# Gate rows and edge placement of a graph network: value parts, degrees, record loads and slot marks rearranged

**Profiler page.** How to read it: one execution, slowest core, us unless ns; L and a number is a source line. 1 busy time by engine, 2 the same in 40 slices (tenths; PEclk the granted TensorE clock), 3 DMA queues, 4 the chain that set the end, 5 groups by cost and what they waited for, 6 DMA issues and landing times. The chain is left out here.

```text
span 9844.7 us, 371308 instructions
## 1 busy us (share of the span) xinstructions
PE 7980.4 (81%) x155927; PEld 7389.6 (75%) x155927; DVE 6211.9 (63%) x15995; ACT 5111.6 (52%) x15184; POOL 6248.3 (63%) x7484
## 2 busy tenths in 40 slices
PE   6566666666628888888779997999799979997999
PEld 6455555555527777777669987999699969996999
DVE  6455555555537777777677776777677767775111
ACT  0122222222227777777657785778577857773000
POOL 0477878777736666666557784888578847882000
PEclk9677777777759999999879997999799979997999
DMA  8412121211115555555446653666366626663665
GB/s 351 174 43 48 43 48 43 47 46 45 38 59 180 179 178 179 176 174 175 136 150 216 217 195 125 216 218 215 106 217 218 222 96 217 219 218 141 253 250 212
DMA packets 691356, 1546.28 MB, mean 157 GB/s; under 512 B 152061, under 2 KB 455461, under 8 KB 672540
## 3 DMA queue, kind: packets, MB, share of 16 engines
q1 hardware_dynamic: 587283, 1446.12, 42.5%
q0 software_dynamic: 102400, 76.26, 3.8%
HBM read 1102.83 MB, written 417.48 MB: 154 GB/s over the span
## 5 line engine op out<-in xcount | busy, mean ns | idle before, releaser
L773 POOL DMA_INDIRECT edge_records<-rec_out,slot_i x1600 | 1941.8, 1214 | 821.4 <-issue 821.4
L1778 ACT ACTIVATE vals<-carry_h,weight 128x49 f32<-128x49 f32 x9604 | 2325.3, 329 | 6.3
L1615 PE MATMUL psum<-TT,hd_t 128*128 128x97 bf16 x28812 | 1523.9, 209 | 142.2 <-DMA hs_t<-one_hots 102.9
L1615 PEld LDWEIGHTS psum<-TT,hd_t 128*128 128x128 fp8e4 x28812 | 1363.1, 98 | 156.5 <-issue 152.8
L1823 POOL TENSOR_TENSOR vals<-vals 128x343 f32<-128x343 f32 x1372 | 1044.5, 761 | 92.7
L716 ACT COPY one_bsT<-psum 49x500 f32<-49x500 f32 x400 | 208.2, 569 | 1656.1 <-PE psum L699 1097.0
L1818 POOL TENSOR_TENSOR vals<-vals 128x343 f32<-128x343 f32 x1372 | 1044.4, 761 | 4.7 <-ACT vals L1778 4.7
L695 PE MATMUL psum<-ident,key 125*125 125x125 bf16 x1600 | 353.9, 309 | 821.9 <-DVE base L747 763.0
L1618 PE MATMUL psum<-ts,hs_t 128*128 128x49 bf16 x28812 | 978.3, 185 | 34.7 <-issue 33.9
L1683 DVE SCALAR_TENSOR_TENSOR xks<-recs,psum 128x343 f32<-128x343 f32 x1372 | 696.7, 508 | 438.7 <-PE psum L1618 423.2
L695 PEld LDWEIGHTS psum<-ident,key 125*125 125x125 bf16 x1600 | 323.0, 217 | 849.5 <-issue 849.5
(11 more groups left out here) (338 smaller groups left out, 18380.7 us busy)
## 6 DMA issues: line engine op xcount, KB each, us to landing
AJ<-adjacency SPq DMA_DIRECT2D x35, 5488.0 KB, 16.8
recs<-attributes SPq DMA_DIRECT2D x196, 686.0 KB, 5.7
hs<-one_hots SPq DMA_DIRECT2D x392, 336.0 KB, 3.0
one_hots<-hots SPq DMA_DIRECT2D x343, 336.0 KB, 5.2
edge_records<-HA SPq DMA_DIRECT2D x49, 2278.5 KB, 49.2
recs_g<-edge_records SPq DMA_DIRECT2D x49, 2278.5 KB, 9.7
recs<-attributes SPq DMA_DIRECT2D x196, 514.5 KB, 3.6
hd_t<-one_hots SPq DMA_DIRECT2D x196, 448.0 KB, 4.5
```

Of the source, the lines that this page charges most:

```text
L773: e.indirect_dma_start(REC[:, :], bass.IndirectOffsetOnAxis(ap=slot_i[:, i % 4, s:s + 1], axis=0), rec_out[:, (i // 2) % 4, s, i % 2, :], ...
L1615: e.matmul(D(g, c), hd_t[:, p, g, c, :], TD[:, k, g * GC + c, :], start=k == 0, stop=k == 2)
L1778: last = e.activation(vals[:, c, 0, :], carry_h[:, par(back), c, :], ACT.Copy, scale=weight[:, par(back), c:c + 1])
```

**Timings so far.**

| what | value |
|---|---|
| timed, median of 3 | 9830.28 us |
| profiled execution, span | 9844.7 us |
| TensorE matmul busy over the span | 7980.4 us (81%) |
| VectorE busy | 6211.9 us (63%) |
| ScalarE busy | 5111.6 us (52%) |
| GpSimd busy | 6248.3 us (63%) |
| gate pass, stretch 3500 to 4000 us: TensorE / VectorE / ScalarE / GpSimd busy | 433.39 / 362.00 / 391.17 / 345.95 us |
| the same stretch, granted TensorE clock | 0.97 |
| a one-hot of 128x896 on VectorE in the gate pass (L1311), mean of 343 | 1092 ns |
| placement, stretch 1000 to 2000 us: TensorE / VectorE / ScalarE / GpSimd busy | 685.08 / 573.48 / 226.41 / 799.72 us |

**Reference program.**

```python
gate = jax.nn.silu(edge_attr @ F1W + F1b) @ F2W + F2b
ei = emb[atom_z[src]]
ej = emb[atom_z[dst]]
gate = gate + (ei * (ej @ adapt)).sum(-1, keepdims=True)
msg = gate * h[dst] * (cw * mj)[:, None]
agg = jax.ops.segment_sum(msg, src, num_segments=N)
tot = jnp.clip(jax.ops.segment_sum(mj, src, num_segments=N), 1e-08, None)
...
row = jnp.concatenate([edge_index[0], loops])
col = jnp.concatenate([edge_index[1], loops])
deg = jax.ops.segment_sum(jnp.ones(row.shape, x.dtype), col, num_segments=n)
```

**Change tried.** Each value keeps three 32-bit words. The three bf16 parts are read in place as the upper halves of these words, so the casts on ScalarE and VectorE and their tile go; GpSimd's two differences stay. The counting of target degrees leaves the gate rows and enters the placement steps: a one-hot of 128 columns and an addition on VectorE, and eight matmuls on TensorE, for each step. Records are loaded once for each group and not once for each row. VectorE's marking of slots is spread over three stages, and the row's sum is added later in the stage. The degree count of the extra chunks is gone too. The diff is cut to its core.

```diff
@@ placement: degrees counted here @@
+            iota_1 = sb(st, "iota_1", [EP, P])
+            hot_lo = sb(st, "hot_lo", [EP, 2, NS, P], BF16)
...
+                deg_ps = bank(4)[:, NS * NB:(NS + 1) * NB]
...
                         for s in range(NS):
                             e.matmul(hist_ps[0:NB, s * NB:(s + 1) * NB], one_bs[:, i % 2, s, :], one_bd[:, i % 2, s, :], start=True, stop=True)
+                        for s in range(NS):
+                            e.matmul(deg_ps, hot_lo[:, i % 2, s, :], one_bd[:, i % 2, s, :], start=s == 0, stop=s == NS - 1)
...
+                    iota128 = iota_1[:, :].unsqueeze(1).broadcast_to([EP, NS, P])
...
                         e.tensor_tensor(one_bs[:, i % 2], iota49, bsv, ALU.is_equal)
+                        e.tensor_tensor(hot_lo[:, i % 2], iota128, fields_s[:, :, i, 1:2].broadcast_to([EP, NS, P]), ALU.is_equal)
...
+                        e.tensor_tensor(DEG[:, :], DEG[:, :], deg_ps, ALU.add)
@@ gate rows: values and their parts @@
-                vals_g = sb(s2, "vals_g", [P, 4, GC, KW])
-                vals3_g = sb(s2, "vals3_g", [P, 4, GC, 3, KW], BF16)
+                vals_g = sb(s2, "vals_g", [P, 4, GC, 3, KW])
...
+                vals_high = (vals_g[:, :, :, :, :].rearrange("p r c k w -> p (r c k w)").bitcast(BF16)
+                             .rearrange("p (r c k w t) -> p r c k w t", r=4, c=GC, k=3, t=2)[:, :, :, :, :, 1])
...
@@ sync: records loaded per group, between the stores of the row before @@
+                    for g in range(NG):
+                        if now:
+                            of_row(recs_loaded[g], 16, back=1)
+                            of_row(gate_made, g + 1, back=2)
...
+                            e.dma_start(recs_g[:, p, cols(g), :].rearrange("p c w -> p (c w)"),
+                                        rec_rows[sl(b), :, g * GC * RW:(g + 1) * GC * RW].rearrange("o p w -> (o p) w")).then_inc(recs_loaded[g].sem, 16)
...
@@ tensor @@
-                        for c in range(GC):
-                            e.matmul(counts[:, of(k) * GC + c:of(k) * GC + c + 1], hots_dst[:, of(k), c, :], ones8[:, :], start=True, stop=True)
...
-                            last = e.matmul(total, hots[:, of(k), 2, c, :], vals3_g[:, ring(k), c, :, :].rearrange("p k w -> p (k w)"),
+                            last = e.matmul(total, hots[:, of(k), 2, c, :], vals_high[:, ring(k), c, :, :],
...
@@ vector @@
                     def make_hot_dst(k):
-                        until(ranked, k - NG)
+                        until(adj_made, k - NG)
...
-                        until(third_part, k - 4)
-                        e.tensor_tensor(vals_g[:, ring(k), :, :], gates[:, :, :], nodes, ALU.mult).then_inc(nodes_taken.sem, 1)
-
-                    def second(k):
-                        until(first_rest, k)
-                        e.tensor_copy(vals3_g[:, ring(k), :, 1, :], vals_g[:, ring(k), :, :]).then_inc(second_part.sem, 1)
+                        until(scattered_g, k - 4)
+                        e.tensor_tensor(vals_g[:, ring(k), :, 0, :], gates[:, :, :], nodes, ALU.mult).then_inc(nodes_taken.sem, 1)
...
-                            e.tensor_tensor(DEG[:, :], DEG[:, :], counts, ALU.add)
...
+                    def mark_filled(k):
...
+                            e.tensor_tensor(slots_g[:, 0], slot, counted[:, 0:NB].unsqueeze(2).broadcast_to([P, NB, KS]), ALU.is_equal).then_inc(slots_begun.sem, 1)
...
+                    def mark_empty(k):
...
+                    def keep_row(k):
...
-                    stages([(6, add_row), (4, take_ranks), (4, make_values), (3, pair_up), (0, make_hot_src), (4, second), (0, make_hot_dst)])
+                    stages([(6, add_row), (4, make_values), (3, pair_up), (0, make_hot_src), (3, take_ranks), (6, keep_row), (0, make_hot_dst), (4, mark_filled), (5, mark_empty)])
@@ scalar @@
-                    def first(k):
-                        until(nodes_taken, k)
-                        until(scattered_g, k - 4)
-                        e.copy(vals3_g[:, ring(k), :, 0, :], vals_g[:, ring(k), :, :]).then_inc(first_part.sem, 1)
...
-                    stages([(1, take_hot(0, src_flipped, src_taken)), (2, take_same), (4, first), (1, take_hot(1, dst_flipped, dst_taken)),
+                    stages([(1, take_hot(0, src_flipped, src_taken)), (2, take_same), (1, take_hot(1, dst_flipped, dst_taken)),
@@ gpsimd @@
-                        e.tensor_tensor(vals_g[:, ring(k), :, :], vals_g[:, ring(k), :, :], vals3_g[:, ring(k), :, 0, :], ALU.subtract).then_inc(first_rest.sem, 1)
+                        until(nodes_taken, k)
+                        e.tensor_tensor(vals_g[:, ring(k), :, 1, :], vals_g[:, ring(k), :, 0, :], vals_high[:, ring(k), :, 0, :], ALU.subtract).then_inc(first_rest.sem, 1)
...
-                        e.tensor_tensor(vals3_g[:, ring(k), :, 2, :], vals_g[:, ring(k), :, :], vals3_g[:, ring(k), :, 1, :], ALU.subtract).then_inc(third_part.sem, 1)
+                        until(first_rest, k)
+                        e.tensor_tensor(vals_g[:, ring(k), :, 2, :], vals_g[:, ring(k), :, 1, :], vals_high[:, ring(k), :, 1, :], ALU.subtract).then_inc(third_part.sem, 1)
```

More of the change, by code:

```diff
@@ L135, in build @@
         adj_taken = Rows("gate_adjacency_taken", NG, "scalar")
-        first_part = Rows("gate_first_part", NG, "scalar")
-        second_part = Rows("gate_second_part", NG, "vector")
         same_made = Rows("gate_same_made", NG, "tensor")
@@ L141, in build @@
         ranks_taken = Rows("gate_ranks_taken", 1, "vector")
+        slots_begun = Rows("gate_slots_begun", 1, "vector")
         slots_made = Rows("gate_slots_made", 1, "vector")
-        recs_loaded = Rows("gate_records_loaded", 16, "sync")
+        recs_loaded = [Rows(f"gate_records_loaded_{g}", 16, "sync") for g in range(NG)]
         slots_stored = Rows("gate_slots_stored", 16, "sync")
@@ L528, in count_cells @@
                 groups = ET // HG
+                serial([v(lambda e: e.tensor_copy(iota_1[:, :], iota_f[0:EP, :]))])
                 if name == "vector":
+                    e.wait_ge(order, count[0])
                     e.tensor_scalar(iota_f[:, :], iota_f[:, :], 1.0, None, ALU.subtract).then_inc(s_hdve, 1)
@@ L1134, in gate_values @@
                 ]
[L1136 to L1140, removed]
             def plain_chunk(j):
@@ L1187, in gate_row @@
                 nodes = bank(5)[:, 0:GC * KW].rearrange("p (c w) -> p c w", c=GC)
-                counts = bank(6)[:, 0:NB]
-                ranks = bank(6)[:, NB:2 * NB]
-                repeats = bank(6)[:, 2 * NB:3 * NB]
+                ranks = bank(6)[:, 0:NB]
+                repeats = bank(6)[:, NB:2 * NB]
+                vals_high = (vals_g[:, :, :, :, :].rearrange("p r c k w -> p (r c k w)").bitcast(BF16)
+                             .rearrange("p (r c k w t) -> p r c k w t", r=4, c=GC, k=3, t=2)[:, :, :, :, :, 1])
                 total = bank(7)[:, 0:3 * KW]
@@ L1206, in gate_row @@
                 if name == "sync":
[L1207 to L1217, removed]
+                    for g in range(NG):
+                        if now:
+                            of_row(recs_loaded[g], 16, back=1)
+                            of_row(gate_made, g + 1, back=2)
+                            of_row(hot_src, g + 1, back=2)
+                            of_row(hot_dst, g + 1, back=2)
+                            of_row(att_copied, g + 1, back=2)
+                            e.dma_start(recs_g[:, p, cols(g), :].rearrange("p c w -> p (c w)"),
+                                        rec_rows[sl(b), :, g * GC * RW:(g + 1) * GC * RW].rearrange("o p w -> (o p) w")).then_inc(recs_loaded[g].sem, 16)
+                        if then:
                             of_row(att_copied, g + 1, back=1)
@@ L1307, in make_hot_src @@
                     def make_hot_src(k):
-                        until_row(recs_loaded, k, 16)
+                        until_row(recs_loaded[of(k)], k, 16)
                         until(scattered_g, k - NG)
@@ L1340, in take_ranks @@
                             until(ranked, k)
-                            e.tensor_tensor(DEG[:, :], DEG[:, :], counts, ALU.add)
-                            e.tensor_scalar(counted[:, :], bank(6)[:, NB:3 * NB], 1.0, None, ALU.add).then_inc(ranks_taken.sem, 1)
+                            e.tensor_scalar(counted[:, :], bank(6)[:, 0:2 * NB], 1.0, None, ALU.add).then_inc(ranks_taken.sem, 1)
+                    slot = iota_f[:, 0:KS].unsqueeze(1).broadcast_to([P, NB, KS])
+                    def mark_filled(k):
+                        if of(k) == NG - 1:
                             until_row(ranks_taken, k)
                             of_row(slots_stored, 16, back=2)
-                            slot = iota_f[:, 0:KS].unsqueeze(1).broadcast_to([P, NB, KS])
-                            e.tensor_tensor(slots_g[:, 0], slot, counted[:, 0:NB].unsqueeze(2).broadcast_to([P, NB, KS]), ALU.is_equal)
```

(14 more changed lines are left out.)

**Forecast.** The prediction took the GpSimd-VectorE loop to bound the gate pass and GpSimd's transfers to pace the placement. Sum: 9830 - 160 (gate pass) + 5 (slowed GpSimd) = 9675 us, likely 9645 to 9725.

**Effect.** Run time went down by 0.67%.

The changed kernel takes 9764.41 us (median of 4 runs, 9753.11 to 9776.88), beside 9833.64 us for the kernel before (median of 4, one run more than above): a ratio of 0.9933, 95% interval 0.9918 to 0.9947; the medians lie 69 us apart. The profiled executions span 9844.7 us before and 9775.1 us after, 69.6 us less. Faster, as forecast, but by less than half of what was forecast.

What follows compares the result with a forecast made beforehand.

Steps and rivals of the forecast that it cites:

- VectorE's extra writes: Placement: VectorE's added writes would slow GpSimd, for which 5 us were allowed.
- VectorE's slack in the placement: Placement: VectorE waits 4.9 us a step for transfers, so the new one-hot and addition, some 1.4 us a step, fit.
- The danger named for the other side: Placement: ranks must precede the next transfers, so 200 x 1.4 = 280 us is added, about 9950 us; slower: 0.03.
- The gate pass's size: Gate pass: a row falls from 40.2 us by 3.3 us, over 49 rows 160 us.
- the loop of ScalarE and TensorE: Gate pass: adjacency, attributes, source one-hot, then transposition, scatter, lookups; keeps 5.22 us a group, 36.5 us a row.
- The gate pass's cause: Gate pass: without VectorE's cast the differences no longer stand between groups' gates; up to 3.7 us a row less.
- the loop of GpSimd and VectorE: Gate pass: gates, first difference, VectorE's cast, one-hots, values, pair sums, next gates; 5.31 us a group before.
- work done once a row: Gate pass: adds 40.2 - 7 x 5.31 = 3.0 us a row to the GpSimd and VectorE groups.
- The casts' place: Gate pass: ScalarE's cast and TensorE's seven count matmuls lie in gaps, so removing them leaves 5.22 us a group.

**Why the prediction missed the time.**

The main cause of the measured outcome: the gate pass got 142.6 us shorter, and the placement gave 61.0 us of it back, because the new one-hot on VectorE holds up GpSimd's transfers. With that one-hot reading one input from PSUM, and all else as changed, the placement's transfers fell from a mean of 1252 to 1203 ns and the placement took 2410.7 us; with the one-hot reading both from SBUF it took 2483.4 us on the same chip. The kernel then ran at 0.9832 of the kernel before, and not at 0.9933, though 73 us are only some 0.007 of that; the rest lies in stages that the edit doesn't touch.

- **The step that failed.** The prediction allowed 5 us for GpSimd slowed in the placement "by VectorE's extra writes". The term was mis-sized twelvefold: it measured 61.0 us, of which the transfers' own durations make 60.7 us (2002.5 against 1941.8 us). The mechanism was named wrongly too: the one-hot writes the same tile in SBUF in both forms, and moving one of its two inputs to PSUM ended the delay. With the one-hot made and never used, the placement was as long as in the changed kernel (72 us longer than in its neighbours on that chip). The sign was in the trace of the kernel before: of 1600 transfers those that started beside VectorE's block one-hots took up to 1.6 us, nearly all others 1.19 us. The new one-hot of 1229 ns met 187 transfers at a mean of 1676 ns. Those that start after it end about 1.06 us after its end, so a longer one-hot delays more of them, and each for longer. Two transfers of the kernel before, the second beside its target block one-hot:

```profile
...
1513.07 1.19 POOL L773 DMA_INDIRECT edge_records<-rec_out,slot_i  x1 [0.30 <-issue]
...
1514.51 0.56 DVE L729 TENSOR_TENSOR hot_bd<-iota_f,bd_f 125x392 bf16<-125x392 f32 x1
1514.57 1.57 POOL L773 DMA_INDIRECT edge_records<-rec_out,slot_i  x1 [0.30 <-issue]
...
```

- The Trainium skill, "SBUF — State Buffer", section "Who interferes with whom", says that a VectorE instruction with two inputs in SBUF contends with a GpSimd instruction that reads SBUF, since its second input comes through a read interface that both share. The traces agree: a mean of 1676 ns beside the one-hot with two SBUF inputs, 1203 ns beside the same one-hot with one. The same section takes `tensor_tensor` not to stall the descriptor generation of GpSimd's DMA, since that needs the write interface and `tensor_tensor` takes only the read one; here the transfer gets its row numbers from a tile in SBUF and was stalled. The measurement decides. That the reading of these numbers is what is stalled is an inference.
- **VectorE's slack in the placement.** The prediction said that the extra VectorE work fits, since VectorE waits 4.9 us a step for landings. It did: the wait fell to 3.9 us and, in the run with one more copy a step, to 3.4 us with no loss. The danger named for the other side, 280 us of VectorE work on the path, did not come. A wait that is slack for VectorE's own time says nothing about what VectorE does to the engine that sets the pace.
- **The gate pass's size.** Forecast were 160 us from a row of 36.9 us; measured are 142.6 us and 37.35 us. Nearly right, and partly by luck, as the next point shows. As forecast, the loop of ScalarE and TensorE sets 5.25 us a group, and GpSimd now follows it.
- **The gate pass's cause.** The prediction put the whole gain down to the cast leaving the loop of GpSimd and VectorE. That part alone, applied to the kernel before, shortened the gate pass by 67.0 us, to 1916.5 us. The prediction did not price the record load at all: with one load of 2278.5 KB a row put back into the changed kernel the gate pass grew by 43.7 us, to 1884.6 us, and the kernel to 0.9997 of before. After such a load TensorE stops, waiting for no engine, until a packet of its instructions has come; these stops mostly end 6 to 19 us after the load's issue. In the gate pass they make 94.3 us before and 27.4 us after, so 67 us of the 142.6 are fewer stops and 76 us are the rest. With the casts alone gone 88.6 us of stops were left. The granted TensorE clock between 3500 and 4000 us, 0.97 before and 1.00 after, was 0.99 in the two kernels with gate passes of 1916.5 and 1884.6 us, so it does not tell these apart, nor does it account for the 76 and 44 us that they take more than the changed kernel. The prediction read the 3.0 us that a row took beyond its seven groups as work done once a row; stops make 94.3 / 49 = 1.9 us a row.
- **What stays open there.** The two gate passes with the big load, 1916.5 and 1884.6 us, are 32 us apart, and their stops, 88.6 and 54.0 us, cover that. Why the second has fewer is not shown: they ran on different chips, and their kernels differ in the degrees, the slot marks and the order on VectorE. Undone singly in the changed kernel, with its small loads, the counts (gate pass of 1835.1 us) and the marks (1822.2 us) cost nothing.
- **The casts' place.** ScalarE's cast and TensorE's seven count matmuls were expected to be worth nothing as they lie in gaps. With the counts back the row took 37.2 us: right for the counts. ScalarE's cast was not tried apart.
- **The attention.** It took 18.3 us more in the changed kernel's trace, though no line of it changed. Over the eight traces it lies between 3863 and 3927 us, so this part was neither forecast nor is it explained. TensorE's waits there for loads of one-hots rose from 102.9 to 114.4 us, which would be 12 of the 18; why is open. Of the miss of some 85 us the placement makes 56, the gate pass 17 and the attention 18; the shorter ways between the stages take 6 off.

By stages (placement, way to the gate pass, gate pass, way to the attention, attention): 61.0 - 5.7 - 142.6 - 0.7 + 18.3 = -69.7 us, against the forecast -160 + 5 = -155 us.

**What to carry to other kernels.**

When work moves to an engine with slack, ask what it does to the engine that sets the pace there, and not only whether it fits. On the chip seen here that means: while GpSimd issues indirect transfers, give VectorE's larger two-input instructions one input in PSUM, where there is room (8 numbers a partition were enough). And when an engine stops without waiting for another, look for a large transfer issued some 6 to 19 us before, and for a packet of instructions that starts just before the stop ends: splitting the load into one for each group was worth 44 to 62 us in this gate pass, with the same bytes moved. Two traces of the same code can differ by 17 us in such a stage, so count the stops before crediting an edit with the difference.

**What was not expected of the hardware.**

- An indirect transfer on GpSimd takes 1.19 us alone. When it starts more than 0.03 us after a VectorE instruction of 1.23 us with both inputs in SBUF, it ends 1.06 us after that instruction's end and takes up to 2.25 us (97 of 97); beside the same instruction with one input in PSUM it takes 1.19 us (29 of 29).
- Arithmetic instructions delay each other too, in both directions. In the changed gate pass VectorE's target one-hot (two inputs in SBUF) takes 1613 ns where it took 1083, and GpSimd's first difference beside it 1469 ns where it took 811. GpSimd had this delay before as well, on its second difference (1584 ns, now 947), so only VectorE's is new, and there it lay in the gaps of a loop that other engines set.
- In the gate pass TensorE stops for 0.25 to 3.7 us at a time, until 16,384 bytes of its instructions have come: 57 to 77 times with a load of 2278.5 KB issued each 38 to 40 us, 12 to 30 times with seven loads of 325.5 KB in its place.
